# Lead of the maximum pass for the second chunk: 24 tiles in place of 20, grown early by single tiles

**Profile.** How to read it: one execution, slowest core, us unless ns; L and a number is a source line. 1 busy time by engine, 2 the same in 40 slices (tenths; PEclk the granted TensorE clock), 3 DMA queues, 4 the chain that set the end, 5 groups by cost and what they waited for, 6 DMA issues and landing times.

```text
span 452.0 us, 24986 instructions
## 1 busy us (share of the span) xinstructions
PE 424.4 (94%) x10620; PEld 280.1 (62%) x10620; DVE 383.3 (85%) x865; ACT 384.7 (85%) x806; POOL 188.6 (42%) x533
## 2 busy tenths in 40 slices
PE   8899999999989899999999999999999999999971
PEld 4566656665656576666666675676666667767540
DVE  4798899898989989989898999899899999988017
ACT  3689988898989789898989897899989999999952
POOL 6666657758873322833531312126426112122011
PEclk9999999999999999999999999999999999999995
DMA  4554431302231200200202001000201000000000
GB/s 134 126 148 140 99 89 57 83 14 67 65 76 56 66 3 5 55 3 25 70 4 67 4 3 55 5 3 4 57 3 39 15 4 4 4 4 3 3 4 24
DMA packets 13167, 19.06 MB, mean 42 GB/s; under 512 B 2044, under 2 KB 9588, under 8 KB 13056
## 3 DMA queue, kind: packets, MB, share of 16 engines
q1 hardware_dynamic: 12408, 16.60, 14.0%
q0 software_dynamic: 416, 0.70, 0.7%
q10 hardware_dynamic: 232, 0.16, 0.1%
HBM read 11.63 MB, written 4.19 MB: 35 GB/s over the span
## 4 chain that ended last, share of the span: by engine, by line
PE 63%; DVE 13%; ACT 11%; issue 5%; POOL 3%; DMA 2%; SPq 1%; ACTq 0%; DVEq 0%; POOLq 0%
PE t_bank L891 20%; PE t_bank L898 19%; PE s_all L872 19%; ACT probs L733 9%; DVE tile_max L1145 7%; ACT q_aug L746 2%; DVE masked_scores L1158 2%; PE t_bank L950 1%; DMA k_parts_dram<-k_parts 1%; PE t_bank L838 1%; DMA q2l_sb<-in_q2lT 1%; PE s_all L876 1%; PE t_bank L970 1%; PE t_bank L959 1%; DMA k_aug<-k_parts_dram 1%
## 5 line engine op out<-in xcount | busy, mean ns | idle before, releaser
L733 ACT ACTIVATE probs<-t_bank 128x512 f32<-128x512 f32 (+3 forms) x640 | 315.6, 537 | 41.4 <-PE t_bank L891 27.8
L891 PE MATMUL t_bank<-q_aug,k_aug 99*32 99x512 bf16 (+3 forms) x2560 | 244.3, 350 | 3.0 <-ACT q_aug L746 0.8
L1145 DVE TENSOR_REDUCE tile_max<-s_all 128x2 f32<-128x1024 f32 x192 | 229.2, 1216 | 19.0 <-PE s_all L872 16.7
L872 PE MATMUL s_all<-k_aug,q_aug 72*32 72x512 bf16 (+3 forms) x2560 | 238.2, 349 | 5.0 <-DVE tile_max L1145 3.5
L898 PE MATMUL t_bank<-probs,v_head 128*32 128x128 f32 x4352 | 234.6, 272 | 3.8 <-POOL probs L553 3.2
L898 PEld LDWEIGHTS t_bank<-probs,v_head 128*32 128x32 f32 x4352 | 143.1, 110 | 64.7 <-issue 5.8
L872 PEld LDWEIGHTS s_all<-k_aug,q_aug 72*32 72x32 bf16 x2560 | 75.3, 96 | 40.9 <-DVE tile_max L1145 29.6
L1158 DVE CUSTOM_DVE_ANT_0 masked_scores<-s_all,mask 128x128 bf16<-128x128 f32 x192 | 85.5, 482 | 9.6 <-PE s_all L872 2.2
L891 PEld LDWEIGHTS t_bank<-q_aug,k_aug 99*32 99x32 bf16 x2560 | 75.7, 94 | 28.2 <-ACT q_aug L746 9.6
L553 POOL TENSOR_SCALAR_AFFINE_SELECT probs<-probs 128x512 f32<-128x512 f32 x64 | 40.8, 638 | 38.5 <-ACT probs L733 22.4
L541 POOL CAST max_parts<-neg_max 128x4 bf16<-128x4 f32 x63 | 12.2, 194 | 99.6 <-DVE neg_max L1164 99.3
(11 more groups left out here) (128 smaller groups left out, 240.7 us busy)
## 6 DMA issues: line engine op xcount, KB each, us to landing
q_aug<-q_parts_dram SPq DMA_DIRECT2D x14, 288.0 KB
k_aug<-k_parts_dram SPq DMA_DIRECT2D x42, 96.0 KB
k_aug<-k_aug SPq DMA_DIRECT2D x12, 108.0 KB
q_parts_dram<-q_parts SPq DMA_DIRECT2D x10, 128.0 KB, 2.5
k_parts_dram<-k_parts SPq DMA_DIRECT2D x10, 128.0 KB, 3.2
xT_sb<-in_xT SPq DMA_DIRECT2D x4, 256.0 KB, 3.5
x_sb<-in_x SPq DMA_DIRECT2D x16, 64.0 KB, 3.0
out<-z SPq DMA_DIRECT2D x3, 256.0 KB, 2.5
```

The source lines that it names most:

```text
L733: act.activation(probs[:, p + o:p + CW], used_bank(BANK_T[g])[:, o:CW], ACT.Exp).then_inc(t_exped, 1)
L872: mm = pe.matmul(s_bank[i % S_RING][m:m + COL, 0:w], q_aug[0:ROWS, u % Q_RING, r * BT + m:r * BT + m + COL], keys, start=True, stop=c > 0)
L891: mm = pe.matmul(bank[m:m + COL, o:CW], k_aug[0:MAXED, j // BC, h, j % BC * BT + m:j % BC * BT + m + COL], q_aug[0:MAXED, u % Q_RING, o:CW ...
L1145: dve.tensor_reduce(tile_max[:, u % M_RING, r:r + 2, cc], scores, AX.X, ALU.max).then_inc(s_reduced, 1)
```

**Old kernel.**

| what | before |
|---|---|
| median of three runs | 454.29 us (453.44 to 455.5) |
| profiled execution: its time, its span | 453.82 us, 452.0 us |
| TensorE matmul busy | 424.4 us (94%) |
| VectorE busy | 383.3 us (85%) |
| ScalarE busy | 384.7 us (85%) |
| GpSimd busy | 188.6 us (42%) |
| VectorE, maximum of a pair of full tiles (line 1145) | 192 of 1216 ns |
| VectorE, maximum of a tile of chunk 0 (the 64 of line 1154) | 484 ns |

**Computes.**

```python
Q = (x @ Wq.T).reshape(b, t, h, d)             # h = 16, d = 8
latent_k, latent_v = x @ Wk_down.T, x @ Wv_down.T
q_lat = einsum('bthd,hdl->bthl', Q, q_to_latent)
logits = einsum('bthl,bsl->bhts', q_lat, latent_k) / sqrt(64)
attn = softmax(where(causal, logits, -1e30))   # the exact row maximum is subtracted
out = heads(einsum('bhts,bsl->bhtl', attn, latent_v)) @ Wout.T
x = layernorm(x + out); x = layernorm(x + quantised_linear(x))
```

**Modification.**

`LEAD` for chunk 1 goes from 20 to 24, and within chunk 0 the lead is no longer 16 throughout: from slot 16 on it grows by one tile in every third slot, until it is 24. Worked out, the lead is the same up to slot 16, goes from 16 to 24 in slots 17 to 37, stays 24 in chunk 1 (slots 64 to 191; before, it grew from 16 to 20 in slots 65 to 71), and grows from 24 to 28 in slots 193 to 199 (before, from 20 to 28 in slots 193 to 207).

```diff
-    LEAD = (16, 20, 28, 36)
+    LEAD = (16, 24, 28, 36)
+
+    def lead(g):
+        c = UNITS[UNIT_OF[g]][0]
+        return LEAD[c] if c else LEAD[0] + min(max(g - 13, 0) // 3, LEAD[1] - LEAD[0])
...
     for g in range(NT):
-        S_UP_TO[g] = min(NT, max(S_UP_TO[g - 1], min(g + 1 + LEAD[UNITS[UNIT_OF[g]][0]], S_UP_TO[g - 1] + 1 + g % 2)))
+        S_UP_TO[g] = min(NT, max(S_UP_TO[g - 1], min(g + 1 + lead(g), S_UP_TO[g - 1] + 1 + g % 2)))
```

**Predicted.** TensorE was taken to bound most of the touched stretch, VectorE the boundary of chunks 0 and 1. Gains of 0.9 and 0.2 us against losses of 0.3 and 0.3 us gave -0.5 us: 453.8 us, range 451.8 to 456.0.

**After the run.** Change in run time: -0.57%.

| | before | after |
|---|---|---|
| median | 454.04 us (452.38 to 459.39, 11 runs) | 451.74 us (449.12 to 452.95, 11 runs) |
| ratio | | 0.9943, 95% interval 0.9919 to 0.9967 |
| span of the profiled execution | 452.0 us | 450.2 us |

The change makes the kernel 0.57% faster, about 2.6 us; the interval allows 1.5 to 3.7 us.

The account below looks back on a forecast made before the run.

Parts of the forecast that it names:

- VectorE binds the boundary of chunks 0 and 1: From 64 to 72 us VectorE is busy for 7.7 of 8 us; of TensorE's 1.2 us idle, 0.9 us should go.
- The start of chunk 2 may give 0.2 us: Four tiles of the maximum pass leave the start of chunk 2, which may save 0.2 us.
- The early slots lose 0.3 us: Slots 17 to 37: eight moved tiles bring 3.9 us of VectorE work, nearly filling it; perhaps 0.3 us of new waits.
- the rows of unit 16 come late: Their first reading tile moves from slot 48 to 40, about 5.3 us after issue, near their estimated landing: 0.3 us lost.
- the strongest way to slower: Unit 16's rows land late, TensorE stops 2 us, VectorE binds early slots: about 456.5 us; slower by over 0.5% had 0.15.
- The 2.5 us of waits for GpSimd's masking stay: Between 35 and 150 us, TensorE's 2.5 us of waits for GpSimd's masking were to remain unchanged.
- Sum: Gains of 1.1 us at the starts of chunks 1 and 2 against 0.6 us of early losses: -0.5 us.

**Why the time fell by more than was forecast.**

**The main cause.** (Times by slots are taken in the traces between the starts of the exponentials of the score tiles, one a slot.) VectorE's maximum reductions set the pace at the starts of chunks 1 and 2, where the maximum pass catches up to a longer lead. The change takes four catch-up tiles out of each start: the first 16 slots of chunk 1 fell from 11.73 to 10.34 us and those of chunk 2 from 13.41 to 11.81 us, 3.0 us in all, and in both VectorE's busy time fell by as much (1.48 and 1.55 us). It does the eight tiles in slots 16 to 48 instead, where VectorE has time to spare; that cost 2.2 us in the compared traces. These slots also vary by themselves: in four kernels in which they are ordered as before they took 19.6, 20.3, 19.6 and 20.7 us, in four with the growth 21.8, 22.2, 21.7 and 21.7 us, so the price is nearer 1.8 us on average. A tile thus costs 0.35 to 0.40 us at the start of a chunk and about 0.23 us early, of which TensorE's own busy time is 0.18 to 0.20 us in each of the three places; the place decides what VectorE adds to it.

That the place is what counts is shown by four kernels. With the lead of 24 but no growth in chunk 0, the start of chunk 1 took 14.09 us and most of the gain was gone (ratio 0.9988, 0.9968 to 1.0008, where the change has 0.9943). With four tiles put into the end of chunk 1 alone, chunk 2 gained the same 1.60 us, but the last 16 slots of chunk 1, where VectorE was 94% busy, lost 1.5 us (ratio 0.9990, 0.9973 to 1.0008). With a lead of 32, eight tiles more at chunk 1 than with the change cost 3.8 us and gave 2.2 us back at chunk 2 (ratio 1.0000). With a lead of 28 four tiles more at chunk 1 cost 1.43 us and four fewer at chunk 2 gave 1.73 us, and the kernel was as fast as with the change (ratio 0.9965, 0.9938 to 0.9992).

The place of the tiles is not the whole gain: of the 2.1 us the two starts and the early slots together make 0.8 us (1.2 us with the averaged price), and another 1.0 us comes from the end of chunk 1, by a way that is only partly settled (below).

**VectorE binds the boundary of chunks 0 and 1; 0.9 us of TensorE's idle should go there.** Right in kind: idle in slots 64 to 80 fell by 0.6 us (1.23 to 0.64 us, by the stages' busy times), and with the moved work the stage is 1.39 us shorter.

**The start of chunk 2 may give 0.2 us.** This step failed by its size. TensorE's idle there fell by 0.9 us (1.39 to 0.50 us), its waits for VectorE's reductions from 1.3 to 0.4 us, and the stage by 1.60 us. The forecast read TensorE's waits up to 150 us only; the start of chunk 2 ran from 146.9 to 160.3 us. VectorE was busy there for 13.00 of 13.41 us, so it bound this start as it bound that of chunk 1, with eight tiles to catch up in place of four.

**The early slots lose 0.3 us, for VectorE is nearly full there, and another 0.3 us, for the rows of unit 16 come late.** Right in sum, but not by these causes, and in part by luck: TensorE's idle in slots 16 to 48 rose from 0.6 to 1.3 us. VectorE's busy time rose by 3.0 us and not by the 3.9 us forecast, and no wait of TensorE that the traces list in these slots is for a reduction. In all four kernels with the growth TensorE waits there for masks of GpSimd (0.4, 0.6, 0.6 and 0.7 us), in none of the four without it. No row gave the time at which the rows of unit 16 land; a wait for a load of key rows, 0.2 us, is in two of the four. So the strongest way to slower, rows that land late and stop TensorE for 2 us, did not come.

**The 2.5 us of waits for GpSimd's masking stay.** This step was wrong: from 35 to 150 us they fell to 0.7 us, and slots 160 to 192 became 0.98 us shorter. In that stretch the kernel before has one wait of 1.0 us for a mask, behind a run of layer norm work and the splitting of a maximum on GpSimd; after, there is none. The forecast took a wait on GpSimd for one that a lead of the maximum pass can't reach, but the lead sets where GpSimd's splitting stands and which tiles fall between a unit's last exponential and its masked values. With the splitting put back to its old place and the lead of 24 kept, one wait of 0.4 us came back and the stretch took 19.98 us: the order is worth 0.33 us of the 0.98. The other 0.65 us stayed with the lead, and how it comes about is not settled. A lead of 28, which falls against the units of eight tiles as 20 does and has the old order, took 20.31 us; a lead of 32, which has the phase and the order of 24, took 20.00 us. Over slots 80 to 160, in which the new phase and the new order act as well, there is no gain (52.47 and 52.50 us).

**Sum.** By time, the stages give +2.2 us early, -0.2 in slots 48 to 64, -1.4 and -1.6 at the two starts and -1.0 at the end of chunk 1, together -2.0 us; the traces differ by 2.11 us from the first exponential to the last, the timed medians by 2.3 us. The forecast counted TensorE's idle and came to -0.5 us. Counted so, these stages give +0.7, -0.2, -0.6, -0.9 and -0.9, together -1.9 us, and what was missing is chunk 2 (0.7 us) and the masks (0.9 us). TensorE's idle was no safe measure, though: in slots 80 to 160 it fell by another 1.2 us (2.5 to 1.3 us) and gave no time, since TensorE's busy time rose from 49.99 to 51.22 us.

The Trainium skill's page "Perfetto Trace Analysis", under "Identifying the Most-Contended Engine", names the engine with the highest occupancy as the one to work on, and does not take the busy share of matmuls for that of TensorE. Over the whole span VectorE and ScalarE come level here, at 85% each, and the rule picks neither. By stage VectorE is at 96 and 97%, ScalarE at 84 and 71%, and those stages are where the tiles were worth moving from. So the trace agrees with the rule when it is asked stage by stage.

**What to carry to other kernels.**

When one pass runs ahead of another and must lengthen its lead, look up which engine is full at the place where it catches up, and put the extra tiles where that engine has slack; a tile cost 0.23 us there and 0.35 to 0.47 us at a boundary that VectorE bound. (Here one tile was added in every third slot; no other spacing was tried there.) A change of lead acts at every boundary to which the lead is carried, so look up the stage at each of them and not just the first. It also moves whatever places are worked out from it: with GpSimd's splitting of the maxima moved three slots earlier and nothing else, GpSimd waited 1.96 us for a maximum, the mask behind it came late, and the kernel took 0.8% longer. And count the gain of a stage in time, not in one engine's idle: 1.2 us of TensorE's idle went in the middle of chunk 1 without any gain.

**What was not expected of the hardware.**

The first exponential started anywhere from 18.84 to 21.07 us after the first instruction over eight profiled kernels whose order of work up to there is the same, and slots 16 to 48 with unchanged order took 19.58 to 20.67 us; loads of rows are waited for in this early part (1.0 us in the trace before, from 20 to 35 us), but that they make the spread is not shown. Later stages repeat far better: the start of chunk 2 took 11.81, 11.82, 11.81 and 11.81 us in the four kernels in which the lead at its beginning was 24. So a difference that is lost in the spread of the spans can be read from the stages.
